# Fourier attention and a small expert network: the loop over pairs of heads in the attention stage is written out

**Trace summary.** One profiled execution on the slowest core, in us unless ns is written; L12 is line 12 of the kernel. 1 busy time (PEld: TensorE's weight loads), 2 busy tenths in 40 slices (PEclk: granted clock), 3 DMA queues, 4 the chain that ended last, 5 costly groups with the idle time before them and its releaser, 6 DMA issues. The chain is left out here.

```text
span 7822.8 us, 101117 instructions
## 1 busy us (share of the span) xinstructions
PE 5686.3 (73%) x25873; PEld 2393.6 (31%) x25873; DVE 6022.1 (77%) x6424; ACT 4378.3 (56%) x5647; POOL 4659.6 (60%) x2209
## 2 busy tenths in 40 slices
PE   1111048888888888888888888888888888886877
PEld 1110013333333333333333333333333333332555
DVE  4324149888888888888888888888888889897444
ACT  3224036666666666666666666666666666664111
POOL 1112137777777777777777777777777777774000
PEclk6555569999999999999999999999999999997666
DMA  6677654545545555555555454554555555554010
GB/s 149 169 178 191 191 154 150 152 151 152 153 151 156 151 156 156 154 151 155 154 155 152 152 155 153 156 154 151 154 149 152 154 153 155 152 159 137 19 28 21
DMA packets 303840, 1141.21 MB, mean 146 GB/s; under 512 B 36941, under 2 KB 67892, under 8 KB 288756
## 3 DMA queue, kind: packets, MB, share of 16 engines
q1 hardware_dynamic: 303220, 1133.75, 49.5%
HBM read 797.41 MB, written 343.39 MB: 146 GB/s over the span
## 5 line engine op out<-in xcount | busy, mean ns | idle before, releaser
L753 PE MATMUL f_slots<-f_wq,f_wk 108*128 108x384 f16 x13828 | 3163.6, 342 | 724.1 <-DVE f_prod L973 253.3
L973 DVE SCALAR_TENSOR_TENSOR f_prod<-f_slots,f_prod 128x768 f32<-128x768 f32 x2592 | 2461.0, 949 | 502.8 <-PE f_slots L753 399.8
L973 DVE SCALAR_TENSOR_TENSOR f_expo<-f_slots,f_expo 128x768 f32<-128x768 f32 x2592 | 2457.6, 948 | 157.5 <-PE f_slots L753 103.0
L1004 POOL TENSOR_TENSOR f_expo<-f_expo,f_last 128x768 f32<-128x768 f32 x865 | 1598.0, 1847 | 1560.8 <-ACT f_last L869 1560.8
L753 PEld LDWEIGHTS f_slots<-f_wq,f_wk 108*128 108x128 f16 x13828 | 1102.8, 101 | 2971.8 <-DVE f_expo L973 950.4
L1010 POOL TENSOR_TENSOR f_prod<-f_prod,f_expo 128x768 f32<-128x768 f32 x864 | 1814.2, 2100 | 17.1 <-DVE f_expo L973 16.8
L744 PE MATMUL f_slots<-f_ex 98*128 98x384 f16 x5190 | 1064.7, 344 | 157.2 <-issue 97.8
L869 ACT ACTIVATE f_last<-f_slots 128x768 f32<-128x768 f32 x865 | 698.6, 808 | 856.9 <-PE f_slots L753 856.9
L862 ACT ACTIVATE f_prod<-f_slots 128x768 f32<-128x768 f32 x865 | 701.0, 810 | 706.8 <-PE f_slots L753 704.5
L855 ACT ACTIVATE f_expo<-f_slots 128x768 f32<-128x768 f32 x865 | 692.6, 801 | 353.6 <-issue 285.9
L876 ACT ACTIVATE f_pow<-f_prod,f_r 128x768 f32<-128x768 f32 x864 | 803.6, 930 | 113.3 <-POOL f_prod L1010 113.3
(11 more groups left out here) (131 smaller groups left out, 3051.6 us busy)
## 6 DMA issues: line engine op xcount, KB each, us to landing
f_wq<-s_feat SPq DMA_DIRECT2D x195, 648.0 KB
f_wk<-s_feat SPq DMA_DIRECT2D x195, 648.0 KB
s_feat<-f_part SPq DMA_DIRECT2D x396, 288.0 KB, 4.3
f_uu<-s_qtrig SPq DMA_DIRECT2D x301, 216.0 KB
f_vb<-s_qtrig SPq DMA_DIRECT2D x301, 216.0 KB
f_uu<-s_ktrig SPq DMA_DIRECT2D x297, 216.0 KB
f_vb<-s_ktrig SPq DMA_DIRECT2D x297, 216.0 KB
f_odd<-s_qpows SPq DMA_DIRECT2D x66, 576.0 KB
```

The source lines that it names most:

```text
L753: mm = nc.tensor.matmul(slots[:, slot, k, 0:QC], wk[:, par, pair, kt], wq[:, par, pair, q], start=True, stop=True)
L973: nc.vector.scalar_tensor_tensor(limb, slots[:, CHAIN_SLOTS[c % 2], :, 0:QC], GNORM, limb, ALU.mult, ALU.mult).then_inc(chained, 1)
L1004: nc.gpsimd.tensor_tensor(expo[:, w % RING], expo[:, w % RING], last[:], ALU.mult).then_inc(joined, 1)
```

**Starting point.**

| what | value |
|---|---|
| median of 3 runs | 7802.99 us (7781.33 to 7840.06) |
| the profiled execution | 7824.61 us, span 7822.8 us |
| instructions in the span | 101117 |
| busy in the span | PE 5686.3 us (73%), DVE 6022.1 (77%), ACT 4378.3 (56%), POOL 4659.6 (60%) |
| from 1500 to 7150 us, inside the loop | DVE busy 5024.31 us of 5650, PE 4697.72, granted TensorE clock 0.93 |
| what the instruction queues moved | 4.75 MB and 2.70 MB |

**Computes.**

```python
q, k, v = split(einsum('bnc,kc->bnk', layernorm(h), w_qkv))      # 8 images x 8 heads, N = 1152, Dh = 16
diff = q[:, :, :, None, :] - k[:, :, None, :, :]
s = where(abs(diff) < 1e-8, R, sin(R * diff) / diff)
a4 = prod(s, axis=-1) ** 4
attn = a4 / (sum(a4, axis=-1) + 1e-6)
h = h + (attn @ v) @ w_proj + b_proj
h = h + ffn(layernorm(h))
```

**Modification.** On each of the five engines the loop over `j` from 1 to 31 becomes a Python loop when the program is built. Body 1 to body 31 then stand in the program one behind the other; `j` is a number, and with it all wait targets, rows and addresses. The order of the operations, their tiles and their semaphores are the same. `BH // 2` is 32.

```diff
@@ sync @@
                     load_pows(1, 1)
                     body(0, True)
-                    with sp.Fori(1, BH // 2) as j:
+                    for j in range(1, BH // 2):
                         body(j, False)
@@ tensor @@
                     step(0, True)
-                    with pe.Fori(1, BH // 2) as j:
+                    for j in range(1, BH // 2):
                         step(j, False)
@@ scalar @@
-                    with act.Fori(1, BH // 2) as j:
+                    for j in range(1, BH // 2):
                         step(j, False)
@@ vector @@
-                    with dve.Fori(1, BH // 2) as j:
+                    for j in range(1, BH // 2):
                         step(j)
@@ gpsimd @@
-                    with pool.Fori(1, BH // 2) as j:
+                    for j in range(1, BH // 2):
                         step(j, False)
```

**Forecast.** VectorE had the most work in the loop (5024 of 5650 us busy), and the seam between bodies lay on the path that sets the end. Taking 275 us off gave 7803 - 275 = 7528 us, range 7465 to 7600.

**Outcome.** The kernel now needs 3.4% less time.

The changed kernel took 7537.12 us (median of 4 runs, 7527.91 to 7556.43) where the kernel before took 7803.63 (4 runs, 7781.33 to 7840.06): a ratio of 0.9657, 95% interval 0.9616 to 0.9699, or 266.5 us less.

What follows compares the result with a forecast made beforehand.

Steps and rivals of the forecast that it cites:

- The step that read the seam: Where the loop jumps back, ScalarE stands 275.9 us in 29 cases, 9.5 each, waiting for nothing shown; this bounds the end.
- The step that took the one seam without a jump as a trial of the change: GpSimd, step 15 of body 0 to step 2 of body 1: 95.1 us without a jump, 105.9 over one.
- The step that gave nothing to constants in the waits: Inside a body, constant waits gain nothing: body 0 has them, yet its steps 2 to 15 take 86.2 us.
- The term for what comes back: Saving of 285 to 323 us cut to 275: seams let transfers and slower engines catch up; TensorE's 0.93 clock may fall.
- a price per jump: At the loop's 30 jumps back: 9.5 us each by the waits (285 us), 10.8 by GpSimd's stretches (323 us).
- The strongest way to the other side: Fetching long straight code stops engines about 15 us per body, not 9.5: about 7970 us; slower by over 1%, chance 0.04.

**Why the prediction was right.**

The forecast was 7528 us in a range of 7465 to 7600; measured were 7537.1.

**The main cause** is ScalarE's stop when its loop jumps back, 9.5 us at each of 30 seams, with TensorE and VectorE waiting behind it. With ScalarE's loop alone written out the kernel took 7595.7 us against 7791.4; with the four other engines written out and ScalarE alone looping it took 7814.2. So about 196 of the 266 us are ScalarE's jump. The other 70 or so are the shorter stops of the other engines (TensorE's shows as 3.3 us a seam once ScalarE's is gone), which save time only after ScalarE's has been removed.

**The step that read the seam** (ScalarE stands for nothing that the profile shows, so it is the jump, and it lies on the path) was right, and the runs showed it directly: in the changed kernel this wait is gone.

**The step that took the one seam without a jump as a trial of the change** was right. On GpSimd the way from step 15 of a body to step 2 of the next took 95.1 us there, where a seam with a jump took 105.9. After the change the first three seams take 95.1, 94.6 and 91.2.

**The step that gave nothing to constants in the waits** was right. With all bodies written out but their waits and addresses still worked out from registers, the kernel executed 16,871 more instructions than the changed one and took 7528.2 us, a ratio of 0.9644 to the kernel before against 0.9657. The prediction had it from body 0, whose stretch from step 2 to step 15 takes 86.2 us; in the loop of the kernel before the same stretch takes 85.8, from this row of GpSimd to the one at 1569.80:

```profile
1484.03 2.63 POOL L998 TENSOR_TENSOR f_evn<-f_evn,f_odd 128x1152 f32<-128x1152 f32 x1
```

**The term for what comes back** was right in its sign and had one of its two reasons wrong. Prices of 285 to 323 us at 30 jumps were cut to 275, and 266.5 came. The part that was left to transfers showed up: TensorE now waits 54.4 us at 23 seams for the next head's loads, a wait that the kernel before doesn't have. That slower engines caught up at the seam was not looked at by itself. The part that was left to the clock went the other way. TensorE was to be granted less once it idled less; from 1500 to 6800 us it was granted 0.96 of full speed in place of 0.93. It was 0.96 as well when only ScalarE's stop had been taken away by eight instructions ahead of its loop, and 0.94 with ScalarE's stop left and all others gone. So the lower clock goes with ScalarE's stop. Around one seam of the kernel before, one of those with the longest time at the lower level, the clock fell to 0.50 after ten microseconds in which TensorE was busy for 4.46, stayed there over the stop and came back after a row in which TensorE was busy throughout (4.00 of 4 us). The fall itself came before ScalarE's stop held TensorE: TensorE had waited 2.5 us for VectorE and 3.3 us at its own jump, which ended at 3360.64. ScalarE's stop came behind that, with TensorE waiting 4.8 us for it up to 3370.21, so it didn't begin the slow stretch; that it prolonged it is not shown.

Busy time by stretch at that seam of the kernel before:

```profile
3350.00:3360.00 10.00, 4.46 (x20) 1.70 (x20) 8.91 (x8) 4.62 (x7) 5.07 (x4) 0.96 0.39 150
3360.00:3364.00 4.00, 3.37 (x12) 1.40 (x14) 0.04 (x1) 0.00 (x0) 3.05 (x2) 0.50 0.49 181
3364.00:3368.00 4.00, 1.41 (x5) 0.08 (x4) 1.78 (x2) 0.00 (x0) 0.00 (x0) 0.50 0.80 214
3368.00:3372.00 4.00, 1.79 (x5) 1.01 (x6) 0.29 (x1) 1.62 (x2) 0.00 (x0) 0.50 0.75 185
3372.00:3376.00 4.00, 4.00 (x11) 1.69 (x10) 2.58 (x3) 1.63 (x2) 0.70 (x1) 0.50 0.82 185
3376.00:3380.00 4.00, 3.84 (x22) 1.60 (x21) 3.35 (x5) 2.92 (x5) 2.93 (x2) 0.96 0.77 161
```

**What the prediction took for granted and the runs didn't bear out** is a price per jump. It reckoned 30 jumps at one price, which came out because the change takes all of them away. With half of the jumps kept (two bodies a turn) the same reckoning gave 7662 us and 7605.8 were measured: by the ratios the 14 jumps left cost 5.4 us each. With all 30 kept and eight small copies put once ahead of ScalarE's loop, the kernel took 7620.4 us against 7789.3, and ScalarE had no stop of its own at all. The 9.5 us belonged to where that loop lay in the program.

**The strongest way to the other side**, that reading the program once from end to end would stop the engines at the far ends of long code, did not come about; its price of 15 us a body stood on no row, and no run shows it. Code that runs straight on was fetched ahead of need: 5.11 MB came through the instruction queues, and from 1500 to 6850 us neither ScalarE, VectorE, GpSimd nor TensorE's matmuls have idle time that nothing in the profile explains. TensorE's weight loads have some, 6.5 us at most, and they overlap with its matmuls: from 1500 to 6800 us the two are busy 1743.08 and 4519.97 us of 5300.

**What to carry to other kernels.**

Where a loop's turn is long and one engine idles at its seam for "issue", look at which engine's stop the others wait for; writing out that engine alone brought 196 of 266 us here, and the other four alone brought nothing. Before a loop is written out, move it: a few instructions ahead of it, or another number of bodies in a turn, may take most of the stop away (169 us here), and a price per jump that was measured at one place doesn't hold at another. Waits on registers needn't be written out for their own sake where the engines wait for each other anyway.

**What the runs showed of the hardware that was not expected.**

A jump back cost the same engine three different amounts, by its place alone. ScalarE's loop of 362 instructions a turn (waits and register sums counted, as the trace has them) stood 9.5 us at its jump in the kernel before. The same loop with a written-out body of 282 instructions ahead of it stood 5.3 us. With eight copies ahead of it, it didn't stop, and 1.23 MB less code was fetched. GpSimd's loop of 161 instructions a turn had no row for issue in the kernel before, and with 320 instructions a turn (two bodies) it stood 53.7 / 14 = 3.8 us.

The 9.5 us are two stops. The next rows are ScalarE's branch and the instructions behind it at one seam, in the kernel before (first fence) and with the eight copies ahead of the loop (second fence). The times at the end of a line are the first and the last start, here the same.

```profile
L924 ACTq COMPARE_BRANCH  x1: 45/45/45, 3165.7 to 3165.7; - x1
L924 ACTq FUSED_REGOPS  x1: 50/50/50, 3171.4 to 3171.4; - x1
...
L854 ACTq ALU_OP  x1: 35/35/35, 3171.5 to 3171.5; - x1
```

```profile
L927 ACTq COMPARE_BRANCH  x1: 45/45/45, 3271.4 to 3271.4; - x1
L927 ACTq FUSED_REGOPS  x1: 50/50/50, 3271.6 to 3271.6; - x1
```

In the kernel before, the first instruction starts 5.7 us after the branch (3165.7 to 3171.4). The second follows 0.1 us later. The third, the exponent (L855), starts only at 3176.49, another 5.0 us on. (ScalarE is still at work when the first stop begins, so its idle time there is 9.71 us and not the sum.) Each of the two stops has two fetches through q14, at 3169.39 and 3169.75 and at 3174.13 and 3174.53. That queue in the kernel before, from 3166 to 3171.4 us (first fence) and from 3171.5 to 3176.4 (second fence): packets, MB, share.

```profile
q14 instruction: 2, 0.02, 1.0%
```

```profile
q14 instruction: 2, 0.02, 1.1%
```

With ScalarE alone looping and the four others written out, one seam has its branch at 3161.4, the next instruction at 3166.5 and the exponent at 3171.62: two stops of about 5 us again, with one packet of q14 in each. So the jump waits twice for fetched code. That the end of a fetched piece lies just behind the loop's second instruction is inferred from where the second stop stands. Eight instructions ahead of the loop were enough to end both stops: the next turn begins 0.2 us after the branch, and no packet of q14 starts in between.

By these traces code is fetched in pieces: q14 moved 2.70 MB in 330 packets, 8.2 kB each, and q8 4.75 MB in 290, 16.4 kB each. The eight copies saved 150 packets, five for each jump. How many instructions a packet holds is an estimate. The changed kernel fetched 5.11 MB and executed 83,039 instructions, 62 bytes for each; the run that kept the registers fetched 6.19 MB and executed 99,910, 62 bytes again; so a packet of q14 holds about 130. By that, ScalarE's loop of 362 instructions, with two of them ahead of the end of a piece, touches four pieces in the kernel before and three with the eight copies, where it didn't stop. With a body ahead of it a few instructions decide between three and four, which the estimate doesn't settle. So a loop longer than one such piece turned without a stop.

What stays open is how many pieces an engine holds and by which rule one is dropped: no run shows it, and the positions of all ends are inferred. q14 also carries code of another engine (with ScalarE's bodies written out in both, it moved 246 packets where the other engines looped and 231 where they didn't), and other shifts than these two were not tried.
